# Another order for all five engines, and the rest parts of tiles 9 and 14 on VectorE

### What is the reference?

```python
x = x + xattn(layernorm(x), ctx_1024, w_q, b_q, w_kv, b_kv, w_out, b_out)
x = x + ffn(layernorm(x), gate_w, ws_in, vs_in, ws_out, e_win, e_vin, e_wout)
# ffn, for all tokens:
g = sigmoid(xf @ gate_w.T)
topv, topi = top_k(g, 4)
wn = topv / sum(topv)
combine = zeros.at[tokens, topi].add(wn)
h = silu(xf @ e_win) * (xf @ e_vin) * combine      # 16 experts of 64
routed = h @ e_wout
shared = silu(xf @ ws_in) * (xf @ vs_in) @ ws_out  # 128 wide
```

### What was edited?

Tiles 9 and 14 join tile 17 in `DVE_LOW`: their rest parts are computed by VectorE, with the same operation on the same operands, and `down` of these tiles waits for VectorE's semaphore. All five order lists are written anew, with the same work in them otherwise; `warm` stands 24 times in the old list of TensorE and 19 times in the new one. The order was searched with durations read from a trace.

```diff
-DVE_LOW = (17,)
+DVE_LOW = (9, 14, 17)
...
 PE_ORDER = """
...
-hidden:2 turn_normal:6 attend:7 project_out:6 turn_ffn:4 turn_ffn:5 turn_heads:7 hidden:3 turn_normal:7 down:0
-project_out:7 hidden:4 hidden:5 hidden:6 turn_ffn:6 turn_ffn:7 hidden:7 gate:1 hidden:8 down:1 hidden:9 down:2
-turn_comb:1 hidden:10 down:3 down:4 down:5 hidden:11 hidden:12 hidden:13 down:6 down:7 down:8 hidden:14 hidden:15
-hidden:16 down:9 down:10 down:11 down:12 down:13 hidden:17 down:14 turn_sum:0 down:15 down:16 down:17 turn_sum:1
-turn_sum:2
+hidden:2 attend:7 project_out:6 turn_ffn:4 turn_ffn:5 turn_heads:7 hidden:3 turn_normal:7 down:0 project_out:7
+hidden:4 hidden:5 hidden:6 turn_ffn:6 turn_ffn:7 hidden:7 gate:1 hidden:8 down:1 down:2 down:3 hidden:9 turn_comb:1
+hidden:10 hidden:11 down:4 down:5 hidden:12 down:6 down:7 down:8 hidden:13 hidden:14 hidden:15 down:9 down:10
+hidden:16 hidden:17 down:11 down:12 down:13 down:14 turn_sum:0 down:15 down:16 down:17 turn_sum:1 turn_sum:2
...
 DVE_ORDER = """
...
-weigh:8 times_value:9 times_value:10 times_value:11 weigh:9 weigh:10 weigh:11 times_value:12 times_value:13 weigh:12
-weigh:13 times_value:14 weigh:14 times_value:15 times_value:16 weigh:15 weigh:16 times_value:17 residual2:0 low:17
-residual2:1 residual2:2
+times_value:9 times_value:10 times_value:11 weigh:9 weigh:10 low:9 weigh:11 times_value:12 weigh:12 times_value:13
+times_value:14 weigh:13 weigh:14 times_value:15 times_value:16 weigh:15 weigh:16 low:14 times_value:17 residual2:0
+low:17 residual2:1 residual2:2
...
 POOL_ORDER = """
...
-low:1 ffn_in_low:1 low:2 low:3 low:4 low:5 low:6 low:7 low:8 low:9 low:10 low:11 low:12 low:13 low:14 low:15 low:16
+scale2:7 low:2 ffn_in_low:1 low:3 low:4 low:5 low:6 low:7 low:8 low:10 low:11 low:12 low:13 low:15 low:16
```

More of the change, by code:

```diff
@@ L90 @@
 warm:0 warm:0 warm:0 warm:0 first_turn_k:0 warm:0 first_project_k:0 warm:0 warm:0 turn:0 warm:0 turn:1 project:0
[L91 to L99, removed]
@@ L100 @@
-score:27 turn_heads:4 shifted:17 turn_ffn:0 turn_ffn:1 turn_ffn:2 turn_max:6 turn_ffn:3 turn_normal:4 attend:5
-project_out:4 score:28 shifted:18 turn_heads:5 gate:0 score:29 turn_normal:5 shifted:19 score:30 project_out:5
-shifted:20 score:31 hidden:0 turn_max:7 attend:6 turn_comb:0 shifted:21 hidden:1 shifted:22 turn_heads:6 shifted:23
-hidden:2 turn_normal:6 attend:7 project_out:6 turn_ffn:4 turn_ffn:5 turn_heads:7 hidden:3 turn_normal:7 down:0
-project_out:7 hidden:4 hidden:5 hidden:6 turn_ffn:6 turn_ffn:7 hidden:7 gate:1 hidden:8 down:1 hidden:9 down:2
@@ L105 @@
-turn_comb:1 hidden:10 down:3 down:4 down:5 hidden:11 hidden:12 hidden:13 down:6 down:7 down:8 hidden:14 hidden:15
-hidden:16 down:9 down:10 down:11 down:12 down:13 hidden:17 down:14 turn_sum:0 down:15 down:16 down:17 turn_sum:1
-turn_sum:2
+project:1 warm:0 warm:0 warm:0 project_v:0 warm:0 project_v:1 warm:0 turn:2 turn:3 warm:0 project:2 project:3 warm:0
+warm:0 score:0 score:1 project_v:2 score:2 score:3 output_bias:0 warm:0 warm:0 turn_max:0 turn:4 project_v:3 warm:0
+shifted:0 shifted:1 score:4 score:5 shifted:2 project:4 score:6 score:7 attend:0 turn_max:1 score:8 score:9
@@ new lines @@
+turn_heads:0 project_v:4 shifted:3 shifted:4 turn_normal:0 turn:5 score:10 score:11 shifted:5 project_out:0
+project:5 score:12 turn_max:2 attend:1 score:13 shifted:6 turn_heads:1 project_v:5 score:14 score:15 turn_normal:1
+shifted:7 turn:6 project_out:1 score:16 shifted:8 project:6 turn_max:3 score:17 attend:2 shifted:9 project_v:6
+turn_heads:2 score:18 shifted:10 score:19 turn_normal:2 shifted:11 score:20 turn:7 project_out:2 score:21 score:22
+turn_max:4 attend:3 score:23 project:7 turn_heads:3 shifted:12 shifted:13 turn_normal:3 score:24 shifted:14
@@ new lines @@
+project_out:3 project_v:7 score:25 turn_max:5 attend:4 score:26 shifted:15 shifted:16 score:27 turn_heads:4
+shifted:17 turn_ffn:0 turn_ffn:1 turn_ffn:2 turn_max:6 turn_ffn:3 turn_normal:4 attend:5 score:28 shifted:18
+turn_heads:5 project_out:4 score:29 gate:0 score:30 turn_normal:5 shifted:19 project_out:5 score:31 shifted:20
+hidden:0 turn_max:7 attend:6 turn_comb:0 shifted:21 turn_heads:6 hidden:1 shifted:22 turn_normal:6 shifted:23
+hidden:2 attend:7 project_out:6 turn_ffn:4 turn_ffn:5 turn_heads:7 hidden:3 turn_normal:7 down:0 project_out:7
@@ L110 @@
 first_turned_k:0 first_high_k:0 norm1:0 norm1:1 turned:0 turned:1 high:0 high:1 norm1:2 norm1:3 values:0 values:1
[L111 to L119, removed]
@@ L120 @@
-round_hidden:6 silu:10 round_hidden:7 round_hidden:8 silu:11 silu:12 silu:13 round_hidden:9 round_hidden:10
-round_hidden:11 silu:14 round_hidden:12 group_sum:0 round_hidden:13 silu:15 silu:16 round_hidden:14 round_hidden:15
-silu:17 round_hidden:16 round_hidden:17 group_sum:1 group_sum:2
+turned:2 turned:3 high:2 high:3 values:2 norm1:4 norm1:5 maxima:0 values:3 turned:4 expo:0 expo:1 expo:2 norm1:6
+high:4 norm1:7 heads_out:0 maxima:1 values:4 expo:3 heads_turned:0 turned:5 expo:4 expo:5 high:5 maxima:2
@@ new lines @@
+heads_out:1 split_high:0 values:5 heads_turned:1 expo:6 turned:6 expo:7 expo:8 high:6 maxima:3 heads_out:2 values:6
+expo:9 expo:10 heads_turned:2 expo:11 split_high:1 turned:7 maxima:4 heads_out:3 norm2:0 high:7 expo:12
+heads_turned:3 expo:13 expo:14 norm2:1 maxima:5 norm2:2 heads_out:4 norm2:3 expo:15 expo:16 expo:17 maxima:6
+ffn_in:0 heads_out:5 heads_turned:4 split_high:2 expo:18 gate_exp:0 values:7 heads_turned:5 expo:19 expo:20 tanh:0
+norm2:4 maxima:7 heads_out:6 comb_turned:0 expo:21 tanh:1 expo:22 round_hidden:0 heads_turned:6 expo:23 tanh:2
@@ new lines @@
+norm2:5 heads_out:7 round_hidden:1 tanh:3 heads_turned:7 round_hidden:2 silu:4 silu:5 norm2:6 norm2:7 silu:6
+ffn_in:1 round_hidden:3 round_hidden:4 gate_exp:1 round_hidden:5 silu:7 silu:8 comb_turned:1 round_hidden:6 silu:9
+silu:10 round_hidden:7 silu:11 round_hidden:8 round_hidden:9 round_hidden:10 silu:12 round_hidden:11 silu:13
+group_sum:0 silu:14 silu:15 round_hidden:12 round_hidden:13 silu:16 silu:17 round_hidden:14 round_hidden:15
+round_hidden:16 round_hidden:17 group_sum:1 group_sum:2
@@ L123 @@
 """
 DVE_ORDER = """
[L125 to L139, removed]
@@ L140 @@
-weigh:8 times_value:9 times_value:10 times_value:11 weigh:9 weigh:10 weigh:11 times_value:12 times_value:13 weigh:12
-weigh:13 times_value:14 weigh:14 times_value:15 times_value:16 weigh:15 weigh:16 times_value:17 residual2:0 low:17
-residual2:1 residual2:2
+preset:0 stats1:0 mean1:0 stats1:1 mean1:1 stats1:2 stats1:3 first_low_k:0 mean1:2 mean1:3 stats1:4 stats1:5 mean1:4
+low_qk:0 low_qk:1 stats1:6 stats1:7 tail_values:0 mean1:5 tail_values:1 mean1:6 mean1:7 keys:0 bias_rows:0 low_qk:2
+part_max:0 part_max:1 tail_values:2 part_max:2 part_max:3 low_qk:3 maxima_b:0 tail_values:3 output_bias:0 part_max:4
@@ new lines @@
+part_max:5 part_max:6 part_max:7 low_qk:4 maxima_b:1 part_max:8 one_over:0 normalise:0 tail_values:4 part_max:9
+part_max:10 part_max:11 residual1:0 stats2:0 maxima_b:2 part_max:12 low_qk:5 part_max:13 one_over:1 mean2:0
+normalise:1 tail_values:5 part_max:14 part_max:15 residual1:1 split_low:0 maxima_b:3 low_qk:6 part_max:16
+part_max:17 one_over:2 normalise:2 part_max:18 tail_values:6 part_max:19 part_max:20 residual1:2 stats2:1 stats2:2
+part_max:21 mean2:1 maxima_b:4 mean2:2 part_max:22 part_max:23 one_over:3 normalise:3 low_qk:7 part_max:24
@@ new lines @@
+residual1:3 stats2:3 mean2:3 part_max:25 maxima_b:5 part_max:26 part_max:27 one_over:4 normalise:4 maxima_b:6
+split_low:1 part_max:28 one_over:5 residual1:4 part_max:29 normalise:5 stats2:4 mean2:4 gate_den:0 part_max:30
+gate_value:0 residual1:5 gate_top:0 part_max:31 gate_best:0 gate_rest:0 gate_keep:0 gate_comb:0 maxima_b:7 gated:0
+times_value:0 one_over:6 stats2:5 normalise:6 tail_values:7 mean2:5 gated:1 times_value:1 split_low:2 gated:2
+times_value:2 residual1:6 weigh:1 one_over:7 stats2:6 normalise:7 weigh:2 gated:3 mean2:6 times_value:3 residual1:7
@@ L143 @@
+stats2:7 mean2:7 times_value:4 times_value:5 weigh:3 weigh:4 weigh:5 times_value:6 gate_den:1 gate_value:1
+gate_top:1 gate_best:1 gate_rest:1 gate_keep:1 gate_comb:1 times_value:7 times_value:8 weigh:6 weigh:7 weigh:8
+times_value:9 times_value:10 times_value:11 weigh:9 weigh:10 low:9 weigh:11 times_value:12 weigh:12 times_value:13
+times_value:14 weigh:13 weigh:14 times_value:15 times_value:16 weigh:15 weigh:16 low:14 times_value:17 residual2:0
+low:17 residual2:1 residual2:2
 """
 SP_ORDER = """
-load:0 load:1 load:2 load:3 load:4 spread_k:0 load_o:0 spread_high:1 spread_q:0 spread_low:1 spread_low:2
@@ L146 @@
[L146 to L149, removed]
+load:0 load:1 load:2 load:3 load:4 spread_k:0 load_o:0 spread_q:0 spread_low:1 spread_high:1 load_w:0 spread_high:2
+spread_low:2 load_w:1 spread_low:3 spread_high:3 spread_high:4 spread_low:4 load_w:2 load_w:3 spread_low:5
@@ L150 @@
+spread_high:5 load_w:4 spread_high:6 spread_low:6 load_w:5 spread_high:7 spread_low:7 store_w:0 send_w:1 send_w:2
```

(9 more changed lines are left out.)

### What did one profiled run look like?

One profiled execution on the slowest core, in us unless ns is written; L12 is line 12 of the kernel. 1 busy time (PEld: TensorE's weight loads), 2 busy tenths in 40 slices (PEclk: granted clock), 3 DMA queues, 4 the chain that ended last, 5 costly groups with the idle time before them and its releaser, 6 DMA issues.

```text
span 108.9 us, 2402 instructions; the slowest of 8 cores (104.1 to 108.9 us)
## 1 busy us (share of the span) xinstructions
PE 98.9 (91%) x780; PEld 81.0 (74%) x780; DVE 78.9 (72%) x217; ACT 72.3 (66%) x167; POOL 68.5 (63%) x94
## 2 busy tenths in 40 slices
PE   3879997999999999999999899999999997998870
PEld 3668895989888988889867678788778785667540
DVE  5261598377899977877847897499859449999820
ACT  3144763877899799998656784679986535584420
POOL 7369209989853979599100690758785925999800
PEclk9999999999999999999859999999999999999998
DMA  1874346994436653800000057303400267630033
GB/s 48 255 198 93 91 145 137 121 161 130 119 103 162 143 107 106 227 29 6 0 0 0 15 149 217 122 0 123 169 11 8 91 207 184 199 92 0 0 96 96
DMA packets 15580, 11.32 MB, mean 104 GB/s; under 512 B 1712, under 2 KB 13488, under 8 KB 15568
## 3 DMA queue, kind: packets, MB, share of 16 engines
q1 hardware_dynamic: 15280, 10.83, 39.2%
q10 hardware_dynamic: 288, 0.35, 0.9%
HBM read 7.50 MB, written 0.59 MB: 74 GB/s over the span
## 4 chain that ended last, share of the span: by engine, by line
PE 49%; DVE 14%; POOL 12%; DMA 10%; ACT 6%; issue 4%; SPq 2%; POOLq 1%; DVEq 0%; ACTq 0%
POOL hid_lo L513 9%; PE back L946 6%; PE exp_ps L927 4%; DVE hid L815 4%; DMA x_s<-in_x 4%; DMA spread_w<-spread_from 3%; DMA spread_from<-combT 3%; PE score_ps L901 3%; PE acc_ps L846 3%; PE comb_ps L927 3%; PE hin_ps L970 2%; DVE mx L711 2%; POOL rs L497 2%; PE vin_ps L1015 2%; PE hin_ps L1015 1%
## 5 line engine op out<-in xcount | busy, mean ns | idle before, releaser
L513 POOL TENSOR_TENSOR hid_lo<-hid,hid_hi 128x512 fp32r<-128x512 f32 x17 | 24.7, 1478 | 5.6 <-ACT hid_hi L638 5.6
L376 POOL TENSOR_TENSOR kz<-kq,ident_s 100x1024 fp32r<-100x1024 f32 (+1 forms) x14 | 16.9, 1229 | 4.3 <-DVE mv L750 3.3
L815 DVE TENSOR_TENSOR hid<-hid,spread_w 128x512 f32<-128x512 f32 x16 | 15.2, 991 | 2.8 <-DMA spread_w<-spread_from 2.7
L638 ACT CAST hid_hi<-hid 128x512 fp32r<-128x512 f32 x18 | 10.9, 619 | 6.9 <-DVE hid L815 6.6
L846 PE MATMUL acc_ps<-mx 128*128 128x128 f32 x48 | 10.5, 355 | 1.9 <-POOL mx L461 1.9
L711 DVE TENSOR_REDUCE mx<-score_ps 128x4 f32<-128x312 f32 x20 | 9.4, 472 | 3.5 <-PE score_ps L902 3.1
L846 PEld LDWEIGHTS acc_ps<-mx 128*128 128x128 f32 x48 | 9.1, 264 | 1.9 <-POOL mx L461 1.9
L504 POOL TENSOR_SCALAR ve<-mv 128x1 f32<-128x1 f32 x8 | 1.8, 229 | 13.3 <-DVE mv L750 12.7
L596 ACT ACTIVATE pT<-exp_ps 128x512 f32<-128x512 f32 (+1 forms) x15 | 8.9, 595 | 1.6 <-PE exp_ps L927 1.3
L927 PE MATMUL exp_ps<-kq,kz 100*128 100x128 f32 (+1 forms) x60 | 8.4, 263 | 0.5 <-ACT pT L596 0.4
L946 PE MATMUL back<-pT,vz 128*32 128x128 f32 x256 | 8.6, 275 | 0.0
(11 more groups left out here) (200 smaller groups left out, 289.7 us busy)
## 6 DMA issues: line engine op xcount, KB each, us to landing
spread_w<-spread_from SPq DMA_DIRECT2D x32, 128.0 KB, 3.2
kq<-qk_part SPq DMA_DIRECT2D x21, 128.0 KB, 3.2
x_s<-in_x SPq DMA_DIRECT2D x3, 128.0 KB, 3.8
ctx_s<-in_ctx SPq DMA_DIRECT2D x3, 128.0 KB, 3.9
win_f<-in_win SPq DMA_DIRECT2D x1, 320.0 KB, 5.1
vin_f<-in_vin SPq DMA_DIRECT2D x1, 320.0 KB, 3.3
wout_f<-in_wout SPq DMA_DIRECT2D x1, 320.0 KB, 3.5
win_f<-in_win SPq DMA_DIRECT2D x1, 256.0 KB, 3.1
```

What stands on the lines that cost most here:

```text
L376: last = eng.tensor_tensor(kz[:, n % 4, :, c0:c0 + QUART * w].rearrange("p u (l k) -> p u l k", l=QUART), kp[:, n % 4, :, k0:k0 + w].bitca ...
L513: pool.tensor_tensor(hid_lo[:, s, :], hid[:, s, :], hid_hi[:, s, :].bitcast(F32), ALU.subtract).then_inc(pool_lo_ok, 1)
L638: nc.scalar.copy(hid_hi[:, s, :], hid[:, s, :]).then_inc(hid_hi_ok, 1)
L815: dve.tensor_tensor(hid[:, q % HBUF, :], hid[:, q % HBUF, :], spread_w[:, routed(q) % WBUF, :], ALU.mult).then_inc(dve_hid_ok, 1)
```

### How long did it take before?

| | |
|---|---|
| time, median of 3 runs | 110.91 us (110.63 to 112.4) |
| the profiled execution's own time | 110.68 us |
| its span on the slowest core (core 2) | 108.9 us |
| spans of the other cores | 104.1 to 108.4 us |
| granted TensorE clock, means of the cores | 0.981 to 1.000 |
| PE / PEld busy | 98.9 us (91%) / 81.0 us (74%) |
| DVE (VectorE) busy | 78.9 us (72%) |
| ACT (ScalarE) busy | 72.3 us (66%) |
| POOL (GpSimd) busy | 68.5 us (63%) |
| chain that ended last, by engine | PE 49%, DVE 14%, POOL 12%, DMA 10%, ACT 6%, issue 4% |

### What was predicted before the run?

GpSimd was taken to set the kernel's end, with VectorE as full there. Gains of 0.5 us in the tail and 0.2 us in the attention half took 110.9 us to 110.2 us, range 108.0 to 112.0.

### Faster or slower?

The edit cost 3.4% of the run time.

| | before | changed |
|---|---|---|
| time, median | 110.77 us (109.95 to 112.4, 4 runs) | 114.81 us (113.3 to 115.03, 4 runs) |
| ratio of the times | | 1.0345, 95% interval 1.0197 to 1.0493 |
| the profiled execution's own time | 110.68 us | 114.68 us |
| its span on the slowest core | 108.9 us (core 2) | 112.7 us (core 1) |
| spans of the other cores | 104.1 to 108.4 us | 106.7 to 111.8 us |

The account below looks back on a forecast made before the run.

Parts of the forecast that it names:

- in the attention half ... I give the new order there 0.2 us: Attention half: TensorE nearly always busy, its work the same bar five unread matmuls; new order gains 0.2 us.
- The other side: Slower outcome: clock falls for longer, 1.7 us, and VectorE's tail unrelieved, 1.1 us, giving 113.7 us; over 2% slower 0.11.
- The sentence on fewer `warm` matmuls and new gaps: From 50 to 60 us: these could cause a second ten us stretch at clock 0.83, costing 1.7 us.
- The tail's term: End of the kernel: moving two rest parts from GpSimd to VectorE gains 0.5 us.
- rest parts of 1.1 us on VectorE: Tail: each rest part added to VectorE takes some 1.1 us, by tile 17's; tile 9's comes nearly free.
- GpSimd's gain of 2.6 us: Tail: GpSimd begins tile 10 roughly 1 us earlier and sheds tile 14's 1.59 us; mostly not paid out.
- The reading behind the term: Tail: rest parts took 1.59 us, 1.30 beside waiting VectorE; two `weigh` beside GpSimd's tiles 9 and 10 lost about 1.0.

### Why was the prediction wrong?

The prediction was 110.2 us with a range of 108.0 to 112.0; the kernel takes 114.8 us, 3.45% more than before.

The main cause is TensorE's clock. The changed order makes TensorE wait 1.10 to 1.45 us, on every core, for the last sequence's expanded keys near 50 us, and behind that, on five of the eight cores, its clock is at 1.2 instead of 2.4 GHz for 3.4 to 10.2 us; before, it was so on four cores there, for 3.4 us each. The lost time, a core's span times one less its mean granted clock, rose from between 1.2 and 1.5 us to 3.0 us a core, and on the slowest core from between 1.2 and 2.0 us to 5.8 us. Moving one instruction, ScalarE's rounding of the weights `vin`, back behind the exponentials takes that wait away on all cores, brings the lost time to 1.0 us a core (in two runs) and the time from 114.8 to 112.7 us. With the weight loads and all three roundings of weights where they stood before, the time is 112.0 us and the lost time 0.9 us a core; with the five unread matmuls put back and the weighting of tile 2 back behind tile 5's product as well, the time is 110.82 us against 110.80 of the kernel before, so that is the whole loss.

The wait does not decide alone how the clock goes. In four kernels whose TensorE waits 0.8 us or more at 49 to 53 us on every core, 6.8 or 10.2 us at half clock begin at 50 to 56 us on 15 of 32 cores; in six without that wait, no stretch there is longer than 3.4 us, on 48 cores. Why some cores keep their clock behind the same wait is open.

- **The step that failed: "in the attention half ... I give the new order there 0.2 us".** It was priced by TensorE's busy share and its unchanged work. A nearly full engine has little to gain there and much to lose: the order of the DMA queue, of ScalarE and of VectorE decides whether its operands are there. None of the three was looked at. In the new order the expansion of the last keys, on GpSimd, ended up beside VectorE's rest part of `vin`, where it takes 3.53 us instead of 2.42 and TensorE waits for it. In place of 0.2 us gained, the first feed-forward tile started at 55.2 us instead of 53.2 us in the mean of the eight cores, and part of the longer half clock came after that.
- **The other side was seen and priced too low.** The sentence on fewer `warm` matmuls and new gaps named the right mechanism and put it at 1.7 us for the clock and 113.7 us in all, but gave slower by over 2% a chance of 0.11. The lost time of the slowest core rose by 3.8 to 4.6 us. Both halves of that sentence bear on it: with the five matmuls put back the changed kernel takes 112.9 us, and the kernel before without them 116.9 us.
- **The early weighting was overlooked.** The weighting of tile 2 was moved ahead of tile 3's gating, where it waits 0.89 us for its DMA on the slowest core and holds TensorE up by 1.2 us on six of eight cores. Undone alone, the time is 113.8 us, within the scatter of the changed kernel's runs, and it is one of the three things that make up the loss together.
- **The tail's term did not pay out, though its stretch got shorter.** Forecast: rest parts of 1.1 us on VectorE, GpSimd's gain of 2.6 us mostly not paid out, 0.5 us in all. Measured: the rest parts of tiles 9 and 14 take 0.68 us on VectorE, and from tile 9's weighting to the end the cores take 1.4 us less. In the kernel before with nothing but that last part this stretch is 0.5 us shorter, but the time is 110.89 us against 110.64, as the same part delays the second group's gate weights by 1.2 us. The reading behind the term was off as well: the rest part of 1.30 us did not run beside a waiting VectorE but beside its two weighings, which took 2.42 us together, and both were over, at 91.73 us, before GpSimd's tile 10 began at 91.86.

That a wait lets the clock fall is what the Trainium skill describes on the page "TensorE: Matmul & The Clock Gate", section "HAM oscillation — how this bites in real kernels", for a kernel whose matmuls wait for DMA between groups. The traces here agree on the direction, for waits on another engine and shorter than that section has in view: 1.18 to 1.45 us ahead of the stretches at half clock on five cores. Cores 2, 4 and 5 had waits of 1.20, 1.34 and 1.10 us there and kept their clock, and four cores of the kernel before had a stretch of 3.4 us with no such wait.

What stays open is the share of each part in time. With VectorE's rest part of `vin` one place later, so that it no longer meets the expansion of the keys, the wait for keys fell to between 0 and 0.59 us, so the meeting makes most of it. But that wait gave way to one two scores on (0.80 to 1.30 us, for VectorE's maxima), and the clock stayed low, at 113.5 us. The times of the changed kernel with one thing undone differ from its own by little more than their intervals, or by less; only all three undone together give the whole loss clearly.

### What carries over to other kernels?

Where one engine is nearly always busy, read a new order by what feeds that engine, queue by queue, and not by its busy share: here the place of one operation of 1.14 us on another engine decided about 2 us of the time. Price a new wait of TensorE with the clock that can go with it, and look at all cores, since the slowest sets the time and cores with the same wait can differ: of eight with a wait of 1.10 to 1.45 us, three kept their clock. An order searched with durations read from one trace takes these as fixed; operations that lengthen each other when they meet, and a clock that follows the order, are not in them.

### What did the runs show that was not expected?

- Five matmuls that nobody reads are worth 6 us to the old order: without them it takes 116.9 us instead of 110.7, with 10.2 us of lost time (span times one less the granted clock) on the slowest core. They bear on what a wait does: five cores of the kernel before wait 0.88 to 1.03 us near 19 us and keep their clock, and without the five matmuls half clock begins there on two of the three cores among 0 to 3 that wait so.
- A stretch at half clock can follow a wait to another place. With the DMA queue's new order and the roundings moved forward in the kernel before, every core waited 0.60 to 0.73 us for ScalarE near 42 us, and on four cores half clock began at 43 to 45 us, where it began on none otherwise. Not every wait does it: in the changed kernel six cores waited 1.2 us for the gating near 70 us and kept their clock, and with only the rounding of `vin` moved, one core waited 1.93 us for keys near 28 us and kept its clock.
- GpSimd's expansion of the keys (2.42 us) and VectorE's rest part of `vin` (1.36 us) take 3.53 and 1.71 us when they meet.
